# The gated delta attention of a decoder rebuilt: loop of two heads, output state formed transposed, block transfers by DMA, a shared ring of PSUM banks

### Which function is being tuned?

```python
qkvz = (x @ w_qkvz).reshape(b, s, HK, 2 * DK + 2 * G * DV)      # 16 heads HK, G = 2, DK = DV = 128
beta, g = sigmoid(b_), -exp(a_log) * softplus(a + dt_bias)
mixed = silu(causal conv of 4 taps over q, k, v, + conv_b)
q, k = l2norm(q) * DK ** (-0.5), l2norm(k)
def step(st, inp):                                                # over the 64 tokens
    st = st * exp(gt)
    delta = (vt - kt . st) * bt
    st = st + kt x delta
    return st, qt . st
o = o * silu(z)
o = o * rsqrt(mean(o * o, -1) + EPS) * norm_w
return o.reshape(b, s, HV * DV) @ w_o
```

### Which lines change?

The attention is rewritten; the later stages are the same.

- The loop's turn holds two heads, with a parity p; bm, knorm, qeps are double by parity, x0, g_bd, vals, og, z_s by chunk. The copies of knorm and qeps at TOUT go.
- All orders (lists `HEAD` and `FIRST`) are new, and SP walks them too.
- QN: GpSimd squares k and q (`kq_sq`), TensorE multiplies by a column of ones (`nbank`), VectorE works on four or eight columns.
- QK: GpSimd multiplies `decay` by `coef` (dk); VectorE makes bm in one pass a chunk.
- TIN is one transpose of 128 partitions, after DMAs ("mv") brought the blocks of the odd quarters to columns 0 to 31 (two issues a chunk). TOUT is one transpose, and eight DMAs carry its blocks into t_bd: four for chunk 0 (`tb_first`), four for the rest (`tb_rest`).
- B1 multiplies 96 columns, and ScalarE alone evicts it. OO has its operands exchanged, so that the output comes out transposed; TO and SC go. SS sums squares by ones on TensorE.
- WO multiplies the gated output with w_o in float32, in two parts a chunk, apart for both value heads, and VectorE scales and adds in four passes a part.
- C, Z, EX and QK share a ring of three banks. Z is formed transposed, as C is.

```diff
+    "QK": dict(kk_ps=1, dk=1, bm=1, mv=32),
+    "TOUT": dict(tout=1, tb_first=64, tb_rest=64),
...
+HEAD = """
+TR.0 C.v.2.0 QN.0 C.v.2.1 QK.0 LDO B1.0 C.q.2.0 LDV.1 LDQ.2 GV.0 C.k.2.0 OO.0 QN.1 WSO QK.1 B1.1 TR.1 SS.0 RS.0
+C.k.3.0 C.v.3.0 C.q.3.0 WO.0.0 GV.1 QN.2 C.v.3.1 Z.2.0 QK.2 B1.2 OO.1 TR.2 QN.3 QK.3 WO.0.1 SS.1 WSQ Z.2.1 GV.2 Z.3.0
+TR.3 E.2 RS.1 TIN C.k.4.0 INV0 Z.3.1 C.q.4.0 B1.3 OO.2 GV.3 WO.1.0 INV1 WSV SS.2 RS.2 C.k.5.0 EX.2.3 WO.1.1 OO.3 INV2
+C.v.5.0 WO.2.0 EX.2.2 EX.2.1 SS.3 RS.3 C.v.4.0 C.q.5.0 INV3 EX.2.0 WO.2.1 C.v.5.1 Z.4.0 Z.5.0 WO.3.0 WO.3.1 C.v.4.1
+Z.4.1 TOUT Z.5.1
+"""
...
+                elif kind == "QK":
+                    c = arg[0]
+                    own = slice(c * PPC, (c + 1) * PPC)
+                    sp.wait_ge(sem["bm"], w.at("bm", 1))
+                    for q in (1, 3):
+                        rows = slice(q * HB, (q + 1) * HB)
+                        sp.dma_start(bm[rows, 1 - p, own, 0:HB], bm[rows, 1 - p, own, HB:S]).then_inc(sem["mv"], 16)
...
+                    for own, e in ((slice(0, PPC), "tb_first"), (slice(PPC, NPB), "tb_rest")):
+                        for q in range(4):
+                            rows = slice(q * HB, (q + 1) * HB)
+                            sp.dma_start(t_bd[rows, own, rows], blk[rows, :].rearrange("p (n s) -> p n s", s=HB)[:, own, :]
+                                         ).then_inc(sem[e], 16)
...
-                            mm = pe.matmul(abank[lo:lo + S, col:col + S], kq[:, c % 2, b, n, :], kq[:, c % 2, b, n, :],
+                            mm = pe.matmul(nbank[:, n * TPC + t:n * TPC + t + 1], kq_sq[:, n, t * P:(t + 1) * P], ones[:],
...
-                        mm = pe.matmul(bbank[:, bank, j, :], x0[:, c * PPC + j, :], vals[:, j, :], start=True, stop=True)
+                        mm = pe.matmul(bbank[:, half, j, :], vals[:, c % 2, j, :], x0[:, c % 2, j, :], start=True, stop=True)
...
+                    for t in range(2):
                         for g in range(G):
-                            for a, b in ((on_hi, wo_hi), (on_hi, wo_lo), (on_lo, wo_hi)):
+                            mm = pe.matmul(bbank[:, half, 2 * (2 * t + g):2 * (2 * t + g) + 2, :].rearrange("p a b -> p (a b)"),
+                                           og[:, c % 2, (2 * part + t) * G + g, :], wo_s[:, g, :], start=True, stop=True)
...
+                            ins = dve.scalar_tensor_tensor(x_acc[:, tile, :], src[:, t, g, :], rstd_o[:, c % 2, j:j + 1],
+                                                           x_acc[:, tile, :], ALU.mult, ALU.add)
```

More of the change, by code:

```diff
@@ L91 @@
     EVENTS[f"INV{part}"] = dict(inv_st=2 * (end - begin) - 1 + (2 if part == 0 else 0), inv=1)
-def pieces():
[L96 to L133, removed]
@@ L143, in pieces @@
-    last = [x for x in last_but_one if not of_next(*x)]
-    return {"first": first, "body": body, "last but one": last_but_one, "last": last}
+        return (kind in ("LDV", "WSV", "QN", "QK", "TIN", "TOUT", *[f"INV{n}" for n in range(len(INV_PARTS))])
+                or (kind == "C" and (arg[0] in "qk" or arg[1] >= NC)) or (kind == "Z" and arg[0] >= NC))
+    first, even, odd = read(FIRST, 1), read(HEAD, 0), read(HEAD, 1)
+    last_but_one = [x for x in even if not of_second_next(*x)]
+    last = [x for x in odd if not of_second_next(*x) and not of_next(*x)]
@@ L147, with ring_banks, __init__ @@
+    return {"first": first, "body": even + odd, "last but one": last_but_one, "last": last}
+def ring_banks(todo, skip):
+    at, n, head = {}, skip, None
+    for kind, arg in todo:
+        if head is not None and arg[-1] != head:
+            n = 0
+        head = arg[-1]
+        if kind in RING:
+            at[kind, arg] = n % RING_SIZE
+            n += 1
+    return at
 class Walk:
-    def __init__(self, todo, i, before, per, events):
+    def __init__(self, todo, i, before, per, events, earlier=()):
@@ L169, in done, with last @@
         return self._value(e, self.marks[kind, arg][e] + self.events[kind][e])
+    def last(self, e, kind, *arg):
+        if (kind, arg) in self.marks:
+            return self.done(e, kind, arg)
+        found = set()
+        for todo in self.earlier:
+            if (kind, arg) in todo:
+                at = todo.index((kind, arg))
+                found.add(sum(self.events[k].get(e, 0) for k, _ in todo[at + 1:]))
+        n = min(found)
+        assert self.before[e] > n, (e, kind, arg)
+        return self._value(e, -n)
     def __iter__(self):
@@ L477, in run @@
-            takers = {"TR": "GV", "GV": "OO", "OO": "TO", "TO": "WO"}
-            users = [None, None]
+            readers = {"B1": "xd", "TR": "v_ev", "GV": "v2", "OO": "gate", "WO": "y"}
+            halves = [None, None]
+            banks = [None] * RING_SIZE
+            small = None
+            if not start:
+                for x in lists["body"] if name != "last" else lists["last but one"]:
+                    if x in turn:
+                        halves[turn[x]] = x
+                    if x in RING_OF[name != "last"]:
+                        banks[RING_OF[name != "last"][x]] = x
+                    if x[0] in SMALL:
+                        small = x
@@ L480, in bank_half @@
             def bank_half(kind, arg):
                 at = turn[kind, arg]
[L483 to L489 removed]
+                if halves[at] is not None:
+                    was, of = halves[at]
+                    pe.wait_ge(sem[readers[was]], w.last(readers[was], was, *of))
```

584 lines of the change are left out of this document (282 added, 302 removed).

### Where does the old version spend its time?

How to read it: one execution, slowest core, us unless ns; L and a number is a source line. 1 busy time by engine, 2 the same in 40 slices (tenths; PEclk the granted TensorE clock), 3 DMA queues, 4 the chain that set the end, 5 groups by cost and what they waited for, 6 DMA issues and landing times. The chain is left out here.

```text
span 2822.2 us, 50077 instructions
## 1 busy us (share of the span) xinstructions
PE 2198.1 (78%) x16224; PEld 1831.0 (65%) x16254; DVE 2034.6 (72%) x3600; ACT 1281.7 (45%) x3113; POOL 878.9 (31%) x1339
## 2 busy tenths in 40 slices
PE   4667888788779888887788888862388788887888
PEld 2466777677668767776677677762166665665666
DVE  5778888978878889788788897752464655646555
ACT  3345546456455464564554545431334333343333
POOL 2526346255263362552643625512000000000000
PEclk8889999999999999999899999986589899889899
DMA  2000000000000000000000000002312212122120
GB/s 58 5 5 16 11 4 11 4 15 11 4 15 11 4 11 4 15 11 4 15 11 4 11 4 12 1 1 57 93 44 57 51 47 66 43 56 52 46 64 5
DMA packets 71633, 67.70 MB, mean 24 GB/s; under 512 B 26814, under 2 KB 61342, under 8 KB 71582
## 3 DMA queue, kind: packets, MB, share of 16 engines
q1 hardware_dynamic: 71582, 67.06, 9.3%
HBM read 51.81 MB, written 14.68 MB: 24 GB/s over the span
## 5 line engine op out<-in xcount | busy, mean ns | idle before, releaser
L1002 POOL TENSOR_TENSOR blk_inv<-blk_inv,blk_tmp 128x31 f32<-128x31 f32 (+15 forms) x496 | 316.4, 638 | 38.9
L823 DVE SCALAR_TENSOR_TENSOR v_t<-cbank,cwv,v_t 128x504 f32<-128x504 f32 (+2 forms) x384 | 279.6, 732 | 39.2 <-ACT v_t L680 30.0
L823 DVE SCALAR_TENSOR_TENSOR kq<-cbank,cwq,kq 128x504 f32<-128x504 f32 (+2 forms) x384 | 279.1, 730 | 39.3 <-ACT kq L680 30.2
L981 POOL TENSOR_TENSOR knorm_next<-k,power 128x4 f32<-128x4 f32 x64 | 64.5, 1008 | 704.0 <-DVE k L839 704.0
L1000 POOL TENSOR_TENSOR blk_tmp<-blk,blk_inv 128x31 f32<-128x31 f32 (+15 forms) x496 | 264.4, 533 | 36.6
L554 PE MATMUL bbank<-bm,t_bd 128*128 128x128 f32 x1024 | 156.4, 316 | 149.3 <-DVE t_bd L873 135.9
L554 PEld LDWEIGHTS bbank<-bm,t_bd 128*128 128x128 f32 x1024 | 146.2, 226 | 156.5 <-DVE t_bd L873 114.9
L718 ACT ACTIVATE vals<-og 128x128 f32<-128x128 f32 x512 | 151.0, 296 | 204.2 <-DVE og L891 201.6
L1349 PE MATMUL sbank<-kpad,qst 128*128 128x512 f32 x256 | 121.9, 547 | 78.7 <-DVE mx L1575 48.0
L1693 POOL TENSOR_SCALAR rs<-mv 128x1 f32<-128x1 f32 x16 | 3.4, 213 | 567.3 <-DVE mv L1595 567.3
L873 DVE STREAM_TRANSPOSE t_bd<-blk_inv 32x1024 f32<-32x1024 f32 x64 | 139.1, 2174 | 43.6 <-POOL blk_inv L1002 42.9
(11 more groups left out here) (236 smaller groups left out, 6761.8 us busy)
## 6 DMA issues: line engine op xcount, KB each, us to landing
wv_raw<-in_L_attn_w_qkvz_dram SPq DMA_DIRECT2D x16, 512.0 KB, 3.4
kst<-k_stacks SPq DMA_DIRECT2D x64, 96.0 KB
qst<-q_stacks SPq DMA_DIRECT2D x64, 96.0 KB
kpad<-k_stacks SPq DMA_DIRECT2D x64, 96.0 KB
qpad<-q_stacks SPq DMA_DIRECT2D x64, 96.0 KB
wq_raw<-in_L_attn_w_qkvz_dram SPq DMA_DIRECT2D x16, 256.0 KB, 2.5
wo_s<-in_L_attn_w_o_dram SPq DMA_DIRECT2D x16, 256.0 KB, 2.6
k_stacks<-kq_hi SPq DMA_DIRECT2D x128, 32.0 KB
```

What stands on the lines that cost most here:

```text
L823: ins = dve.scalar_tensor_tensor(view[:, :, back:], proj[:, :, 0:S - back], taps[:, TAPS - 1 - back:TAPS - back], view[:, :, back:], ALU.m ...
L1002: ins = pool.tensor_tensor(inv[:, j + 1:, 0:upto], inv[:, j + 1:, 0:upto], tmp[:, 0:below, 0:upto], ALU.subtract)
```

### What were the times without the change?

| | |
|---|---|
| median of 3 runs | 2828.41 us (2825.41 to 2831.17) |
| span of the profiled execution, first to last instruction | 2822.2 us |
| PE busy | 2198.1 us, 78% |
| DVE busy | 2034.6 us, 72% |
| ACT busy | 1281.7 us, 45% |
| POOL busy | 878.9 us, 31% |
| PE's granted clock, mean | 0.898 of full speed |

### Did it help?

Change in run time: -8.5%.

The changed kernel takes **2585.34 us** (median; 2582.43 to 2588.68) where the kernel before, on the same chip, takes 2829.79 (2825.41 to 2832.80): 0.9146 of it, 95% interval 0.9129 to 0.9163. The prediction was 2560, with 2460 to 2690 as its range: right in sign and range, 25 us too low. The profiled execution took 2585.73 us around a span of 2583.9.

A forecast was written before the change was run, and what follows sets the result against it. Each head was bound by two serial halves: VectorE full, then GpSimd's inverse path. Span 2822.2 less 243 (15 heads), 13 (first list) and 13 (last head) gave 2553; with 6.2 outside the span, 2560 us (2460 to 2690).

The forecast's parts named there:

- The cycle and its two halves: Attention head: B1.0 to bm's end, then TIN, inverse, TOUT and transfers in series; 37.8 + 58.4 = 96.2 us, from 112.4.
- Covered, with 3 us to spare: Second half of a head: 56 us of TensorE work fits under the path's 58.4 + 1.3 us.
- The mis-sized terms: TensorE's unit prices in a head: QN and SS 1.1 us, B1 with 96 columns 1.4, C or Z 1.40.
- The 4 us of joins: First half of a head: in-order handovers between four engines cost 4 us (0 to 8).
- The floor under small matmuls: TensorE's QN and SS: by a cited 25 ns floor alone, 0.4 us a unit and 83 us a head.
- WO: Output projection on TensorE: 8 units of 1.72 us, 13.8 us a head against 11.5, a loss.
- The transposes: TIN and TOUT on VectorE, 2.0 and 2.2 us: they lose 12.5 us a head, transfers give back all but 4.
- First list and last head: The attention's two ends outside the 15 heads: 13 us less (5 to 20) and 13 less (0 to 25).
- Rival (a): GpSimd's squares hold TensorE before QN, 8 to 9 us a head: 2697 us; chance 0.18.
- (c): Block transfers around TIN and TOUT land one after another, 21.5 us more a head: 2882 us, slower; chance 0.05.
- (d): Attention heads without joins, with low ends of transfers and QN: 90.5 us a head, 2465 us; chance 0.06.
- Rival (b): Two-head loop's code is fetched again each turn: 48 us back if two engines stand, 2608 us; chance 0.11.

The follow-up runs named there:

- run 10: Changed kernel with QN's and SS's squares and ones in float32r and WSQ (VectorE's wq_lo) moved ahead, behind QK.2: 2482.27 us.
- run 1: Changed kernel without the last 11 of the inverse's 31 substitution rows, so the inverse is incomplete: 2575.45 us.
- run 4: Changed kernel with TIN and TOUT again as four transposes of 32 partitions each, without block transfers: 2715.12 us.
- run 5: Kernel before with its attention loop body written twice on all engines, two heads a turn: 2856.27 us.
- run 2: Changed kernel with QN's and SS's squares and ones in float32r, one record a matmul in place of two: 2491.53 us.
- run 3: Changed kernel with both the float32r squares and ones and the inverse cut by its last 11 rows: 2457.82 us.
- run 6: Kernel before with the attention's loop body written twice for VectorE alone: 2857.77 us.
- run 7: Kernel before with the attention's loop body written twice for TensorE, ScalarE and GpSimd, once for VectorE: 2824.88 us.
- run 9: Changed kernel with B1.0 moved back to first in a head's list of units: 2758.14 us.

### Why was the prediction right, and where it was off?

- **The cycle and its two halves**: right. 39.5 and 59.0 us were forecast as 37.8 and 58.4. TIN ended 6.4 us after bm (forecast 5.5; in run 10 the transfers had landed after 2.8 and TIN takes 2.0, the rest is VectorE's queue), the inverse took 43.8 (45.7), TOUT 2.1 after a wait of 1.2 behind a C's taps (2.2); the transfers landed 3.9 behind it (5.0, at least 4.6), and B1.0 started 5.5 behind it.
- **"Covered, with 3 us to spare"**: this step failed. The prediction had 56 us of TensorE's work under a path of 59.7, so that the path set the half. From QK.3 to the next B1.0 TensorE takes 61.6 us (775.40 to 837.03), 60.0 of them work, and the path 60.0 (to 835.45, where the blocks land): TensorE is the longer one and the chain does not set the half. The first run shows it, with a chain 12 us shorter and the same head. That the half came out near the forecast is luck: the two bounds lie 1.6 us apart.
- **The mis-sized terms**: QN and SS, 1.72 a unit for 1.1, 5.0 us a head; B1's gain from 96 columns, 1.82 for 1.4, 1.7 a head; C and Z, whose first record behind a unit of another kind takes 0.32 us to the next start and not 0.23, 2.0. The upper bounds that I gave (1.8 both times) were the truth. I had the row for it: B1's pace belongs to its 128 columns of weights. The 4 us of joins were not there (1.9 of idle), which took back part.
- **The floor under small matmuls** that I cited from the Trainium skill ("TensorE: Matmul & The Clock Gate", § Wait — 56ns, not 53.3ns?; 25 ns) isn't what these units meet: 16 records of one column take 0.107 to 0.111 us each. The same page of the Trainium skill (§ LDWEIGHTS) gives a weight load in ns as its columns divided by 1.2, whatever the rows: an estimate of 107 ns for 128 columns. The trace agrees, with 0.107 to 0.120 us a record for 1, 2, 96 and 128 moving columns; QK's records, with 64 columns of weights, take 0.064 (1.03 us for 16). That section I should have weighed.
- **WO** 1.69 (1.72), **VectorE** at 69 of 100 (75 or less), **TensorE** at 98 (over 90), clock 1.00, transposes 2.0 and 2.1: as forecast.
- **The transposes**: I let transfers give back all but 4 us of the 12.5. Undone, they cost 8.3 us a head (run 4): I had counted the chain, not what else stands in VectorE's queue behind 8 us of TIN, nor GpSimd's square behind the branch.
- **First list and last head**: 19.2 and 16.9 for 13 and 13, inside their bounds. **The rest** lost 6.8 us, most of it in the last stretch, 732 us at a clock of 0.88 where the kernel before has 726 at 0.90. Its instruction packets there are as few as before, so it is not what run 5 met; its cause stays open.
- **Rival (a)**, the squares on GpSimd: TensorE waited 0.2 us for them. **(c)**, transfers in a queue: they land side by side, in 2.0 and 2.8 us, and TensorE waited for them only in the last head (6.9, the end of the inverse and TOUT included). **(d)** needed less TensorE work, and runs 2 and 3 came near its 90.5 by taking some away. Its sum was wrong: 90.5 a head is 5.7 less than the forecast, which makes 2474 and not 2465.
- **Rival (b)**, code fetched each turn, is true in mechanism and wrong in price. The page's instruction queues after, answering:

```profile
q8 instruction: 102, 1.67, 0.3%
q14 instruction: 93, 0.76, 0.1%
```

GpSimd stands up to 2.9 us before the square at each branch, in 6 of 13 heads. (The profile puts these stands down to ScalarE's v_t, but in a head without the branch the square starts before that operation does, at 828.25 against 829.71.) But a head with the branch in it takes 98.7 and one without 98.5 (medians of 6 and 7): 1 us in all. In run 1, with less code in the loop, GpSimd does not stand there, q14 moves 44 packets from 150 to 1500 us in place of 74, and the heads are no shorter. In run 2, with TensorE faster, the same stand shows: 94.3 against 91.9 (means), and TensorE waits for it. The rule cited from the Trainium skill ("Runtime: NRT & Kernel Launch", § Instruction fetch mechanics), that a taken branch out of the instructions held waits for a fetch, the trace so bears out for GpSimd. These are the waits of run 2 (200 to 1400 us), of GpSimd and of TensorE:

```profile
POOL kq_sq L965 <- issue: 17.3, 6, 3.1
```

```profile
PE nbank L561 <- POOL kq_sq L965: 7.8, 6, 1.5
...
PE bbank L579 <- DMA t_bd<-blk: 3.3, 7, 0.7
```

### What carries over to other kernels?

When a chain is shortened until it just fits beside an engine, price that engine's whole loop as closely as the chain: whichever is longer by a microsecond sets the time, and a shorter one gives nothing. For matmuls with their own weights and no more than 128 moving columns count records times the weights' columns; fewer moving columns give nothing, fewer records do. The order of units is worth as much as the operations, and a longer body of one loop can slow a later loop whose code is untouched.

### What was not expected of the hardware?

- VectorE's wq_lo, a product of two operands from SBUF, took 2.77 us beside GpSimd's E and 0.68 away from it (run 10). It ended at 782.44, 0.55 after E's end (778.27 + 3.62 = 781.89): it waited E out, though the trace shows it as busy. All 14 such passes from 186 to 1472 us end 0.55 after E's end, also the one that started 1.1 us later (1.67 long). The four passes of WO ahead of it, also beside E, with one operand in PSUM, kept their 0.43 each. The prediction had put E beside TIN at no cost.
- Doubling VectorE's code in one loop cost 33 us in a later one (runs 5 to 7).
- A TensorE that stands 6 us and soon again 2.7 us pays about as much for the clock as for the stands: of the 17 us lost in such a head of run 9, 7.8 are idle time (9.7 in place of 1.9), the other 9 slower units. With the first stand alone it is 5.0 of 7.7.
